# Relation layer of a two-layer graph network: node windows taken two at a time

## The edit

The relation layer's loop goes over pairs of windows. Four gather buffers (two pairs) lie in the arena; VectorE's operations cover both windows of a pair, 96 slots in place of 48; the weights' sum is kept as a 17th column of the accumulator; index blocks are fetched two at a time, one pair ahead. The loop body holds two pairs. The edge features are split in 22 chunks (75 rows per partition) in place of 50 (33 rows), one chunk for each pair until they are through. The second layer is as before.

```diff
-ECH = 50
+ECH = 22
...
+        row4 = at(17300, 4 * S * D, GP).rearrange("p (a q s d) -> p a q s d", a=2, q=2, d=D)
+        pair4 = at(17300 + 4 * S * D, 4 * S, GP, I32).rearrange("p (a q s) -> p a q s", a=2, q=2)
...
                 pool.reg_mov(r, 0)
 
-            def pair_block(w, q):
-                pool.wait_ge(m["bst_ready"], w + 1)
+            def pair_blocks(i, a):
+                pool.wait_ge(m["bst_ready"], i + 1)
                 pool.sem_inc(m["passed"], 1)
-                pool.indirect_dma_start(out=blkidx[:, q, :], out_offset=None, in_=pairp_d.rearrange("(e a) -> e a", a=1),
-                                        in_offset=bass.IndirectOffsetOnAxis(ap=bst[:, q:q + 1].bitcast(U32), axis=0)).then_inc(m["blk_in"], 16)
+                for q in range(2):
+                    pool.indirect_dma_start(out=pair4[:, a, q, :], out_offset=None, in_=pairp_d.rearrange("(e a) -> e a", a=1),
+                                            in_offset=bass.IndirectOffsetOnAxis(ap=bst[:, q:q + 1].bitcast(U32), axis=0)).then_inc(m["blk_in"], 16)
+
+            def table_row(a, q, s):
+                pool.indirect_dma_start(out=row4[:, a, q, s, :], out_offset=None, in_=table_d,
+                                        in_offset=bass.IndirectOffsetOnAxis(ap=pair4[:, a, q, s:s + 1].bitcast(U32), axis=0)).then_inc(tgath[a], 16)
 
             def gather(rows, idx, q, b, n, done):
                 for s in range(b * n, (b + 1) * n):
                     pool.indirect_dma_start(out=gath[:, q, s, :], out_offset=None, in_=rows,
                                             in_offset=bass.IndirectOffsetOnAxis(ap=idx[:, q, s:s + 1].bitcast(U32), axis=0)).then_inc(done[q], 16)
 
-            pair_block(0, 0)
-            with pool.Fori(0, pairs) as i:
+            def gather_pair(i, a):
+                pool.wait_ge(m["blk_in"], i * 32 + 32)
+                pool.wait_ge(m["l0_math"], i + 1)
+                pool.sem_inc(m["passed"], 1)
                 for q in range(2):
-                    k = 2 * i + q
-                    _, ns = window_slots(pool, k)
-                    pool.wait_ge(m["blk_in"], 16 * k + 16)
-                    pool.wait_ge(m["l0_math"], k + 1)
-                    pool.sem_inc(m["passed"], 1)
-                    for b in range(MINS):
-                        gather(table_d, blkidx, q, b, 1, tgath)
-                    if q:
-                        pool.wait_ge(tgath[0], pool.snap(cum[0]) * 16)
-                        pool.sem_inc(m["passed"], 1)
-                    else:
-                        with pool.If(i > 0):
-                            pool.wait_ge(tgath[1], pool.snap(cum[1]) * 16)
+                    _, ns = window_slots(pool, 2 * i + q)
+                    pool.reg_add(cum[a], cum[a], ns)
+                    for s in range(MINS):
+                        table_row(a, q, s)
+                    with ExitStack() as deeper:
+                        for s in range(MINS, S):
+                            deeper.enter_context(pool.If(ns > s))
+                            table_row(a, q, s)
+                    if q == 0:
+                        if a:
+                            pool.wait_ge(tgath[0], pool.snap(cum[0]) * 16)
                             pool.sem_inc(m["passed"], 1)
-                    pair_block(k + 1, 1 - q)
-                    with ExitStack() as deeper:
-                        for b in range(MINS, S):
-                            deeper.enter_context(pool.If(ns > b))
-                            gather(table_d, blkidx, q, b, 1, tgath)
-                    pool.reg_add(cum[q], cum[q], ns)
-            pool.wait_ge(m["blk_in"], pairs * 32 + 16)
+                        else:
+                            with pool.If(i > 0):
+                                pool.wait_ge(tgath[1], pool.snap(cum[1]) * 16)
+                                pool.sem_inc(m["passed"], 1)
+                        pair_blocks(i + 1, 1 - a)
+
+            pair_blocks(0, 0)
+            with pool.Fori(0, (pairs + 1) // 2) as t:
+                gather_pair(2 * t, 0)
+                with pool.If(pairs > 2 * t + 1):
+                    gather_pair(2 * t + 1, 1)
+            pool.wait_ge(m["blk_in"], pairs * 32 + 32)
...
-                for q in range(2):
-                    k = 2 * i + q
-                    act.wait_ge(m["n2_ready"], k + 1)
-                    nc.scalar.activation(sl[:, 2, :], sl[:, 1, :], ACT.Sqrt)
-                    nc.scalar.drain()
-                    nc.scalar.activation(sl[:, 3, :], sl[:, 2, :], ACT.Tanh, scale=SQC).then_inc(m["th_ready"], 1)
+                act.wait_ge(m["n2_ready"], i + 1)
+                nc.scalar.activation(sl[:, 2, :, :], sl[:, 1, :, :], ACT.Sqrt, scale=CURV)
+                nc.scalar.drain()
+                nc.scalar.activation(sl[:, 3, :, :], sl[:, 2, :, :], ACT.Tanh).then_inc(m["th_ready"], 1)
...
+            def pair_start(i):
+                for q in range(2):
+                    k = 2 * i + q
+                    dve.reg_mov(codes[q], dve.value_load(tabgn[:, ds(k, 1)], min_val=0, max_val=GC * GSTEP + GSTEP - 1))
+                    g = dve.snap(codes[q], min_val=0, max_val=GC * GSTEP + GSTEP - 1) // GSTEP
+                    n = tabs[0:GP, ds(k, 1)]
+                    V.scalar_tensor_tensor(bstf[:, q:q + 1], n, float(S), start[:, ds(g, 1)], ALU.mult, ALU.add)
+                    V.scalar_tensor_tensor(rem[:, q:q + 1], n, -float(S), deg[:, ds(g, 1)], ALU.mult, ALU.add)
+                V.drain()
+                V.tensor_scalar(bst[:], bstf[:], float(E), None, ALU.min)
+                V.drain().then_inc(m["bst_ready"], 1)
...
-            with dve.Fori(0, pairs) as i:
+            def sum_pair(i, a, t):
+                G = row4[:, a, :, :, :]
+                gs = []
                 for q in range(2):
-                    k = 2 * i + q
-                    G = gath[:, q, :, :]
-                    g, ns = window_slots(dve, k)
-                    dve.reg_add(cum[q], cum[q], ns)
-                    V.tensor_scalar(valid[:, q, :], iotaf[:, 0:S], rem[:, q:q + 1], None, ALU.is_lt)
-                    V.drain()
-                    dve.wait_ge(m["blk_in"], 16 * k + 16)
-                    dve.sem_inc(m["passed"], 1)
-                    window_start(k + 2, q, m["bst_ready"])
-                    dve.wait_ge(tgath[q], dve.snap(cum[q]) * 16)
-                    tt(sq, G, G, ALU.mult)
-                    row_sum(sl[:, 0, :], sq)
-                    V.tensor_scalar(sl[:, 1, :], sl[:, 0, :], MIN_NORM, None, ALU.max).then_inc(m["n2_ready"], 1)
-                    dve.wait_ge(m["th_ready"], k + 1)
-                    ts(sl[:, 2, :], sl[:, 2, :], SQC, None, ALU.mult)
-                    V.reciprocal(sl[:, 4, :], sl[:, 2, :])
-                    V.drain()
-                    tt(sl[:, 3, :], sl[:, 3, :], sl[:, 4, :], ALU.mult)
-                    tt(sl[:, 4, :], sl[:, 3, :], sl[:, 3, :], ALU.mult)
-                    tt(sl[:, 4, :], sl[:, 4, :], sl[:, 0, :], ALU.mult)
-                    ts(sl[:, 4, :], sl[:, 4, :], -CURV, 1.0, ALU.mult, ALU.add)
-                    ts(sl[:, 4, :], sl[:, 4, :], EPS, 0.5, ALU.add, ALU.mult)
-                    V.reciprocal(sl[:, 5, :], sl[:, 4, :])
-                    V.drain()
-                    tt(sl[:, 5, :], sl[:, 5, :], valid[:, q, :], ALU.mult)
-                    row_sum(lsum[:], sl[:, 5, :])
-                    tt(sl[:, 3, :], sl[:, 3, :], sl[:, 5, :], ALU.mult)
-                    V.tensor_tensor(sq, G, bc(sl[:, 3, :], D), ALU.mult)
-                    V.drain().then_inc(m["l0_math"], 1)
-                    row_sum(nsum[:], sq.rearrange("p s d -> p d s"))
-                    V.tensor_tensor(numer[:, ds(g, 1), :].rearrange("p a d -> p (a d)"),
-                                    numer[:, ds(g, 1), :].rearrange("p a d -> p (a d)"), nsum[:], ALU.add)
-                    V.tensor_tensor(lamsum[:, ds(g, 1)], lamsum[:, ds(g, 1)], lsum[:], ALU.add)
-                    V.drain()
-                    with dve.If(i < ECH // 2):
-                        with dve.If(i > 0):
-                            dve.wait_ge(m[f"ef6_out{q}"], i * 16)
-                            dve.sem_inc(m["passed"], 1)
-                        split_chunk(i, q)
-
-            dve.wait_ge(m["blk_in"], pairs * 32 + 16)
+                    v = dve.snap(codes[q], min_val=0, max_val=GC * GSTEP + GSTEP - 1)
+                    gs.append(dve.snap(v // GSTEP, min_val=0, max_val=GC))
+                    dve.reg_add(cum[a], cum[a], (v % GSTEP) // 4 * HALF + v % 4 + 1)
+                    V.tensor_scalar(valid[:, q, :], iotaf[:, 0:S], rem[:, q:q + 1], 2.0, ALU.is_lt, ALU.mult)
+                V.drain()
+                dve.wait_ge(m["blk_in"], i * 32 + 32)
+                dve.sem_inc(m["passed"], 1)
+                pair_start(i + 1)
+                y, lam = sq[:, :, :, 0:D], sq[:, :, :, D]
+                dve.wait_ge(tgath[a], dve.snap(cum[a]) * 16)
+                tt(y, G, G, ALU.mult)
```

(63 more changed lines are left out.)

## What the kernel has to compute

```python
h_tan = log_map_zero(h, c)                                   # c = 0.01
msg = exp_map_zero(einsum('ei,eio->eo', h_tan[src], rel_weight[etype]) + rel_emb[etype], c)
w = en / (segment_sum(en, dst)[dst] + EPS)                   # en = deg[dst] ** -0.5
wl = w * 2.0 / (1.0 - c * sum(msg * msg, axis=-1) + EPS)
numer = segment_sum(wl[:, None] * msg, dst)
denom = segment_sum(wl, dst) + EPS
h_new = mobius_add(project_to_ball(numer / denom[:, None], c), exp_map_zero(h_tan @ loop_weight, c), c)
```

## Baseline

| | before |
|---|---|
| time, median of 3 runs | 6086.51 us (6085.43 to 6090.32) |
| profiled execution | 6086.35 us, span 6084.6 us |
| GpSimd (POOL) busy | 4044.2 us, 66%, 3713 instructions |
| VectorE (DVE) busy | 3552.2 us, 58%, 4221 instructions |
| TensorE (PE) busy | 2746.2 us, 45% |
| ScalarE (ACT) busy | 1201.6 us, 20% |
| chain that ended last | POOL 28%, PE 20%, issue 15%, DVEq 15%, DVE 12% |
| table gathers, first and last start | 467.1 and 2674.7 us |

### Profiler output for the unedited kernel

How to read it: one execution, slowest core, us unless ns; L and a number is a source line. 1 busy time by engine, 2 the same in 40 slices (tenths; PEclk the granted TensorE clock), 3 DMA queues, 4 the chain that set the end, 5 groups by cost and what they waited for, 6 DMA issues and landing times.

```text
span 6084.6 us, 57323 instructions
## 1 busy us (share of the span) xinstructions
PE 2746.2 (45%) x13577; PEld 1950.6 (32%) x13578; DVE 3552.2 (58%) x4221; ACT 1201.6 (20%) x1509; POOL 4044.2 (66%) x3713
## 2 busy tenths in 40 slices
PE   2550000000000000001677777888788787877787
PEld 1110000000000000000455555656566565655555
DVE  8601222222222223342688888888888888888887
ACT  2440000000000000010222222222222222232222
POOL 2226777777777777757466676666666666677663
PEclk9855555555555555555898888888888888888888
DMA  5881111111111111110011011111111111111110
GB/s 143 271 257 33 28 26 28 30 29 28 28 35 28 35 35 35 35 38 14 21 21 21 21 21 21 21 21 29 21 21 29 21 29 21 29 22 28 29 29 19
DMA packets 157960, 251.70 MB, mean 41 GB/s; under 512 B 73726, under 2 KB 130563, under 8 KB 145156
## 3 DMA queue, kind: packets, MB, share of 16 engines
q0 software_dynamic: 126192, 100.10, 9.3%
q1 hardware_dynamic: 31711, 151.31, 7.6%
q10 hardware_dynamic: 32, 0.01, 0.0%
HBM read 113.57 MB, written 136.63 MB: 41 GB/s over the span
## 4 chain that ended last, share of the span: by engine, by line
POOL 28%; PE 20%; issue 15%; DVEq 15%; DVE 12%; DMA 6%; POOLq 1%; ACT 1%; SPq 0%; ACTq 0%
POOL gath L354 27%; PE psS L563 9%; DVEq L1210 7%; PE psS L568 6%; DMA table<-arena 4%; DVE stage L1171 4%; PE psW L557 3%; DVE stage L1213 2%; DVEq L1178 2%; DVEq L1138 2%; DVEq L1171 1%; DVE arena L1171 1%; DVEq L1125 1%; DMA gath<-h_dram,hidx 1%; PE psW L511 1%
## 5 line engine op out<-in xcount | busy, mean ns | idle before, releaser
L354 POOL DMA_INDIRECT gath<-h_dram,hidx x1695 | 1977.9, 1167 | 982.4 <-issue 519.0
L354 POOL DMA_INDIRECT gath<-table,blkidx x1646 | 1641.0, 997 | 507.5 <-issue 503.9
L551 PE MATMUL psT<-identb,stage 128*100 128x128 bf16 x2448 | 231.7, 255 | 2338.4 <-DVEq L1125 2322.6
L568 PE MATMUL psS<-stage,ident 128*128 128x256 f32 x3390 | 943.5, 435 | 156.4 <-DVE stage L1213 155.6
L551 PEld LDWEIGHTS psT<-identb,stage 128*100 128x100 bf16 x2448 | 208.4, 154 | 2375.1 <-DVEq L1125 2280.4
L563 PE MATMUL psS<-arena,ident 128*128 128x256 f32 x3390 | 829.5, 382 | 0.2 <-issue 0.2
L568 PEld LDWEIGHTS psS<-stage,ident 128*128 128x128 f32 x3390 | 714.9, 218 | 311.9 <-DVE stage L1213 199.0
L1171 DVE TENSOR_TENSOR arena<-psW,gath 128x768 f32 (+1 forms) x565 | 522.3, 952 | 483.6 <-DMA gath<-h_dram,hidx 274.1
L769 DVE TENSOR_TENSOR work<-gath 128x768 f32<-128x768 f32 x50 | 48.1, 962 | 1285.8 <-DMA gath<-table,blkidx 1285.8
L557 PE MATMUL psW<-wst,stage 100*128 100x256 bf16 x3390 | 574.1, 290 | 282.5 <-DVE arena L1171 206.0
L563 PEld LDWEIGHTS psS<-arena,ident 128*128 128x128 f32 x3390 | 606.0, 192 | 70.3 <-issue 0.4
(11 more groups left out here) (224 smaller groups left out, 2433.7 us busy)
## 6 DMA issues: line engine op xcount, KB each, us to landing
table<-arena SPq DMA_DIRECT2D x50, 1610.0 KB
ef<-arena SPq DMA_DIRECT2D x50, 805.7 KB
gath<-h_dram,hidx POOLq DMA_INDIRECT x1695
gath<-table,blkidx POOLq DMA_INDIRECT x1646, 2.4
arena<-in_edge_attr SPq DMA_DIRECT2D x50, 257.8 KB
table<-arena SPq DMA_DIRECT2D x50, 186.9 KB
arena<-first_dram POOLq DMA_DIRECT2D x1, 915.5 KB, 12.8
info<-info_dram POOLq DMA_DIRECT2D x2, 432.0 KB, 7.6
```

Source lines behind the costliest of these rows:

```text
L354: pool.indirect_dma_start(out=gath[:, q, s, :], out_offset=None, in_=rows, in_offset=bass.IndirectOffsetOnAxis(ap=idx[:, q, s:s + 1].bitca ...
L551: last = nc.tensor.transpose(psTb[0:KE, t % 2, j, 0:GP], efs[:, 8 * t + j, :], identb[0:GP, 0:GP])
L568: nc.tensor.matmul(psS[0:GP, IO:2 * IO], ident[0:GP, 0:GP], prod[:, c0:c0 + IO], start=False, stop=False)
```

## Expected

GpSimd's table gathers were taken to bound the kernel; about 162 us of stretching in place of 87, 75 us more, with nothing net at the layer's end, gave 6160 us, range 6095 to 6185 (slower 0.78, same 0.13, faster 0.09).

## Measured

The edit cost 0.65% of the run time.

The kernel after takes 6125.76 us (median of 8 runs, 6116.49 to 6129.67), the kernel before, run beside it, 6085.10 us (8 runs, 6079.98 to 6090.32). The ratio is 1.0065, 95% interval [1.0055, 1.0076]: 40.7 us more. The profiled execution took 6128.74 us, its span is 6127.0 us.

A forecast was written before the change was run, and what follows sets the result against it.

The forecast's parts named there:

- The bound: Relation layer, about 466 to 2677 us: GpSimd's 1646 gathers bound it; VectorE, idle 1285.8 us, gains nothing from saved work.
- The main cause: Gathers in the layer: a VectorE multiply or copy holds them until it ends; longer operations add 75 us.
- The other side: Same gathers: long operations let them through between elements, fewer small operations give 15 us back: 6071 us; faster had 0.09.
- The step that was off: Stretching per pair of windows: 1.5 and 1.3 us for two multiplies, about 4.1 for the chunk, 7.0 in all; about 162 us.
- The chunk's part: Four operations of a 75-row feature chunk: about 4.1 us of gather stretching, in 22 pairs with a chunk.
- A reading: Gather meeting the 768-element multiply in the kernel before: takes 1.67 us, ends 0.83 us after the multiply.
- The layer's end: After the gathers: paired arithmetic some 5 us longer, no chunk left there some 4 us shorter, nothing net.

## Looking back

### Why the prediction was right in its direction and too high in its size

- **The bound.** That GpSimd's gathers bound the layer, and that what is taken off VectorE is worth nothing, held. After the change VectorE waits 1595.3 us for gathers in place of 1285.8, and the time rose.
- **The main cause.** The loss of 40.7 us comes from longer single operations of VectorE, which hold gathers off until they end: the 1646 gathers are busy 1685.2 us in place of 1641.0, 44.2 us more, at an unchanged median of 0.944 us. Summed over the layer, the time above 0.944 us that gathers spend held up, called stretching here, went from 88.1 to 132.0 us. The kernel before with nothing but 22 long feature chunks in place of 50 short ones took 6126.9 us, 44.7 more than the kernel before beside it. The changed kernel with each chunk operation cut into three took 6066.6 us, and with the row multiplies cut in two as well 6036.3, 0.9929 [0.9912, 0.9945] of the kernel before, though the cuts raised VectorE's busy time (3449.5, 3471.0 and 3475.9 us).
- **The other side.** By the strongest way to a faster kernel (6071 us), a long operation would let gathers through between its elements, and stretching would follow VectorE's summed time. The change itself speaks against it: VectorE's busy time fell from 3552.2 to 3449.5 us and the stretching rose from 88.1 to 132.0. The cut kernels refute it: more summed time, 132.0 us of stretching down to 69.7 and 44.5.
- **The step that was off** is the size of one term, 7.0 us of stretching per pair of windows: 1.5 and 1.3 us for the two row multiplies and 4.1 for the feature chunk (in sum 6.9). It gave 162 us in the layer, against the 132.0 measured; so the forecast rise was 75 us, the measured one 40.7. About 13 of the 30 us are the multiplies'. The first cost 1.45 us in each of 24 pairs (34.7 us), close to the forecast. When the second began, a gather was 0.46 to 0.87 us old in 24 of the 25 pairs, and all 24 took their 0.94 to 0.95 us; only the next gather, which started inside the multiply, stood. So the second multiply cost 0.9 us and not 1.3. Had it held the older gather to 0.09 us past its own end, as the second copy of a chunk does, that would have been 1.4 us: in one pair the older gather began at 1776.38 and the multiply ended at 1778.61, so it would have ended at 1778.70 in place of 1777.32. This is my estimate from those rows.
- **The chunk's part.** Another 15 us are here: 3.4 us per chunk in place of 4.1. That every chunk operation takes part in holding gathers was right; what this costs depends on the moment. The same 22 long chunks in the otherwise unchanged kernel before cost 89.8 us, 4.1 per chunk. In the change the gather that is held by both the subtraction and the copy after it starts 0.99 us into the subtraction in place of 0.30, and takes 2.01 us in place of 2.69; over the 22 chunks that is 23.3 us of stretching in place of 38.5.
- **A reading.** The forecast has the gather under the multiply end 0.83 us after it. Its rows give 0.81 (1747.84 + 1.67 against 1747.74 + 0.96). Nothing hangs on it.
- **What the parts cost alone.** Stretching under the multiplies went from 42.0 to 56.8 us, under the chunks from 46.1 to 75.2. The pairs with 50 short chunks took 6098.3 us, 16 above the kernel before. Its profile shows about 6 us of stretching and 14.8 us behind the last gather, of which 8.5 are the layer's last operations of VectorE; the other 6 lie in the second layer, and their cause stays open. The first gather starts 6.7 us earlier there, which takes part of this back. The parts do not add exactly (44.7 and 16.1 against 40.7). Two things in the traces go that way: with the pairs the gathers meet the long chunks at a cheaper moment (75.2 against 89.8 us), and 22 chunks leave none behind the last gather (3411.4 us to the end against 3424.7 with 50).
- **The layer's end.** Forecast as nothing net: from the last gather to the end it was 1.5 us more.

Which operation holds which gather, in the traces: a multiply or subtraction holds a gather that starts inside it, until 0.81 to 0.83 us after its own end (48 of the 49 gathers that started inside a row multiply of the change; the other started 0.02 us behind the multiply's start, and there the multiply took 1.81 us in place of 1.76), and leaves alone one that is under way (0.46 to 0.87 us old in the change, and 0.17 us old with the multiplies cut in two). A copy from fp32 to bf16 also holds a gather that is 0.49 us old, to 0.09 us past its end, and leaves alone those that are 0.67 to 0.75 us old.

The Trainium skill ("SBUF — State Buffer", section "SBUF: two separate sides") names such a mechanism: one port pair is an exclusive lock between VectorE and GpSimd, taken by VectorE operations in a two-port mode, and by those with two SBUF inputs only against a GpSimd operation that reads SBUF. The traces agree in that the multiplies and subtractions, with two inputs, stop a gather only at its start, and the bf16 copies also later. The page also says that whichever operation starts first keeps the pair for the whole instruction. The traces differ: a 1.76 us multiply that began 0.47 us into a gather was not held up, and the gather was not either. That the start of a gather is its reading of indices and the later point its writing of descriptors is my inference; no run here separates them, and none shows in which mode the copies ran.

### What to carry to other kernels

Where GpSimd's gathers bound a stretch, as here, look at the length of each single VectorE operation before VectorE's busy time: merging operations to save VectorE's overhead can lose, and cutting them can win. Here the same four operations in twelve pieces gave 59 us back for 1.0 us more VectorE time per chunk. The length is not all: the same 22 long chunks cost 89.8 or 75.2 us of stretching, by the moment at which the gathers met them. Look in the groups for a mean above the median duration, and in the timeline for what the long ones lie under.

### What was not expected of the hardware

- A run of short operations costs far less than its pieces' lengths suggest: under a cut chunk of 12 operations and 7.3 us, the gathers lost 0.7 us in all. The gather that came 0.02 us after the third piece of the subtraction had begun was not stretched in any of the 22 chunks (0.94 to 0.95 us), while the piece took 0.62 to 0.63 us in place of 0.57.
- The hold is not mutual for a gather's whole time. The second multiply of a pair began while a gather was under way in 24 pairs of the change. It was itself not longer than others (1.76 us), and the gather not either (0.94 to 0.95 us).
- A copy, too, can be the one that waits. The chunk's first copy takes 2.06 us in the kernel before with 22 chunks. In the change it takes 2.07 to 2.16 us, the longer the younger the gather that it finds under way: the gather's age at the copy's start (0.67 to 0.75 us) and the copy's duration sum to 2.82 or 2.83 us in all 22 chunks. That is as if the copy waited until the gather was about 0.77 us old, an estimate from these numbers (2.83 less 2.06).
- The reductions (1.75 and 2.88 us) stretched no gather: the 72 that started inside one in the layer of the change took 0.95 us at most.
- The first gather starts between 457.3 and 467.6 us in six profiles, with little changed ahead of it (a fill of the four new gather buffers), and between 461.3 and 467.1 us in the two kernels that have not even that; so some microseconds of difference between two profiles lie ahead of the layer.
